# Graph attention layer on eight cores: a first stage in a new order, with six low parts made by TensorE

### What is the reference?

```python
def _L0_gnn_ref(node_features, adjacency_matrix, attn_w_src, attn_w_dst, attn_b):
    s_src = jnp.einsum('bnh,h->bn', node_features, attn_w_src)
    s_dst = jnp.einsum('bnh,h->bn', node_features, attn_w_dst)
    scores = s_src[:, :, None] + s_dst[:, None, :] + attn_b[0]
    scores = jax.nn.leaky_relu(scores, negative_slope=0.2)
    adj = adjacency_matrix.astype(jnp.float32) + jnp.eye(N, dtype=jnp.float32)[None]
    scores = jnp.where(adj == 0, -jnp.inf, scores)
    attn = jax.nn.softmax(scores, axis=-1)
    return jnp.einsum('bij,bjh->bih', attn, node_features)

h = jnp.maximum(_layernorm(x, axis=-1), 0.0)       # x: (8, 2048, 512) float32
x = x + _L0_gnn_ref(h, adj, ...)                   # adj: (8, 2048, 2048) int32
```

### What does the change do?

The queue of SyncE carries only x. The weight vectors and the bias arrive as single rows on ScalarE's queue, are spread over the partitions by TensorE products with a row of ones, and are copied to their tiles by ScalarE. All adjacency loads of the first block are issued after the fifth to the eighth step of the normalisation (before: the first one after the second step). In the first block ScalarE opens four pairs instead of two. Tiles 4 to 9 of `h_lo` are summed by TensorE (identity times h, minus identity times `h_hi`) and taken from PSUM by ScalarE; VectorE keeps the other ten tiles. The dummy products have 512 columns instead of 128 and are fewer (8, 4, 14 instead of 16, 8, 30). The first `prob_lo` is made ahead of the second pair's scores, and the places of several later steps in the loop move by one or two units.

```diff
-    ACT_OPENS_0 = 2
+    ACT_OPENS_0 = 4
+    PE_LO = [4, 5, 6, 7, 8, 9]
+    DVE_LO = [0, 1, 5, 6, 7]
...
-        for k, at in enumerate((5, 6, 7, 9, 10, 11, 12, 12)):
+        for k, at in enumerate((6, 7, 8, 9, 9, 10, 11, 11)):
...
-        for g, at in enumerate((4, 5, 7, 10)):
+        for g, at in enumerate((4, 6, 7, 9)):
...
-    SUM_S_AT = {1: (0, 1), 2: (K, K + 1, K + 2), 3: (2 * K, 2 * K + 1, 2 * K + 2, 2 * K + 2)}
-    H_LO_AT = {0: 4, 1: 5, 2: 6, 3: 7}
+    SUM_S_AT = {1: (0, 1), 2: (K, K, K + 1), 3: (2 * K, 2 * K, 2 * K + 1, 2 * K + 1)}
+    H_LO_AT = {0: 5, 1: 6, 2: 7}
+    S_AT = {1: 3, 2: 2, 3: 2}
+    FOLD_AT = {1: 4, 2: 3, 3: 3}
+    GATES_AT = {1: 5, 2: 4, 3: 4}
+    SPREAD_S_AT = {1: 9, 2: 7, 3: 7}
+    TURN_AT = {1: 11, 2: 9, 3: 9}
+    SPREAD_GATE_AT = {1: 13, 2: 11, 3: 11}
...  SyncE
                 sp.dma_start(x_sb[:, tiles, :], x_tiles[:, tiles, :]).then_inc(x_loaded[k], 16)
-                if k == 0:
-                    sp.dma_start(w_sb[:, :, :], w_cols).then_inc(columns_loaded, 16)
-                if k == 1:
-                    spread_row(w_dst_b, w_dst, w_dst_loaded)
-            spread_row(bias_b, attn_b, bias_loaded)
-            spread_row(w_src_b, w_src, w_src_loaded)
...  GpSimd
                 norm_scalars(k)
-                if k == 1:
-                    load_adj(0, 0)
-                if k >= K - G + 1:
+                if k >= K - G:
                     load_adj(0, k - (K - G))
...  ScalarE
+            def low_part_of_h(m):
+                act.wait_ge(h_lo_summed, m + 1)
+                nc.scalar.activation(h_lo[:, PE_LO[m], 0:H], acc[1 + m % 4][:, 0:H], ACT.Copy).then_inc(h_lo_by_act, 1)
...
+            act.dma_start(w_row[:, 0, :], w_dst.rearrange("(a h) -> a h", a=1)).then_inc(rows_loaded, 16)
+            act.dma_start(w_row[:, 1, :], w_src.rearrange("(a h) -> a h", a=1)).then_inc(rows_loaded, 16)
+            act.dma_start(bias_row, attn_b.rearrange("(a h) -> a h", a=1)).then_inc(rows_loaded, 16)
+            act.dma_start(w_sb[:, :, :], w_cols).then_inc(columns_loaded, 16)
...
+            act.wait_ge(rows_spread, 1)
+            nc.scalar.activation(w_dst_b[:, :], acc_rest[:, 0:H], ACT.Copy).then_inc(spread_taken, 1)
+            nc.scalar.activation(w_src_b[:, :], turn_ps[:, :, :].rearrange("p w i -> p (w i)"), ACT.Copy).then_inc(spread_taken, 1)
+            nc.scalar.activation(bias_steep[:, :], acc[BANKS - 1][:, 0:1], ACT.Copy, scale=STEEP).then_inc(spread_taken, 1)
...
             high_part_of_h(0)
-            for k in range(ACT_OPENS_0):
-                open_pair(0, k)
-                high_part_of_h(k + 1)
-            for k in range(ACT_OPENS_0 + 1, K - 1):
-                high_part_of_h(k)
-                if k == K - 3:
-                    take_s_row(0)
+            high_part_of_h(1)
+            open_pair(0, 0)
+            open_pair(0, 1)
+            high_part_of_h(2)
+            open_pair(0, 2)
+            open_pair(0, 3)
+            high_part_of_h(3)
+            low_part_of_h(0)
+            low_part_of_h(1)
+            high_part_of_h(4)
+            low_part_of_h(2)
+            low_part_of_h(3)
+            take_s_row(0)
+            low_part_of_h(4)
+            low_part_of_h(5)
             take_gate_row(0)
             for u in range(2):
                 exponentials(u)
                 high_half(u)
+            high_part_of_h(5)
             exponentials(2)
             exponentials(3)
             high_halves(1)
-            high_part_of_h(K - 1)
+            high_part_of_h(6)
+            high_part_of_h(7)
...  VectorE
             sum_dot(10, 0)
+            norm_stats(7)
             sum_dot(11, 0)
-            make_masks(0, 0)
-            norm_stats(7)
             sum_dot(12, 0)
             sum_dot(13, 0)
-            make_masks(0, 1)
+            make_masks(0, 0)
             sum_dot(14, 0)
             sum_dot(15, 0)
             set_s_steep(0)
-            open_pair(0, 2)
+            make_masks(0, 1)
             set_s_lo(0)
-            low_part_of_h(0)
             search(0, 1)
-            open_pair(0, 3)
-            search(0, 2)
-            search(0, 3)
             make_masks(0, 2)
             open_pair(0, 4)
+            search(0, 2)
             open_pair(0, 5)
+            search(0, 3)
             search(0, 4)
             search(0, 5)
-            low_part_of_h(1)
             make_masks(0, 3)
...
             gates(0)
-            low_part_of_h(2)
-            for u in range(2):
-                close_unit(u)
-                score_unit(u)
+            low_part_of_h(0)
+            close_unit(0)
+            score_unit(0)
+            close_unit(1)
+            score_unit(1)
+            low_half(0)
             close_pair(1)
+            low_half(1)
             score_unit(2)
             score_unit(3)
-            low_half(0)
-            low_half(1)
-            low_part_of_h(3)
             make_masks(1, 0)
+            low_part_of_h(1)
...  TensorE
+            def sum_h_lo(m):
+                t = PE_LO[m]
+                pe.wait_ge(h_hi_ready, t // 2 + 1)
...
+                nc.tensor.matmul(acc[1 + m % 4][:, 0:H], ident_f[:, :], h_full[:, t, :], start=True, stop=False)
+                nc.tensor.matmul(acc[1 + m % 4][:, 0:H], minus_ident[:, :], h_hi[:, t, 0:H], start=False,
+                                 stop=True).then_inc(h_lo_summed, 1)
+
             def keep_clock(count):
-                pe.wait_ge(turned_dots_ready, len(TURNED))
                 for _ in range(count):
-                    nc.tensor.matmul(acc[BANKS - 1][:, 0:P], ident_h[:, 0, :], ident_h[:, 0, :], start=True, stop=True)
+                    nc.tensor.matmul(acc[BANKS - 1][:, 0:H], ident_h[:, 0, :], h_hi[:, 0, 0:H], start=True, stop=True)
...
+            for m in range(4):
+                sum_h_lo(m)
             spread_s(0)
+            for m in range(4, len(PE_LO)):
+                sum_h_lo(m)
             pe.wait_ge(searched, K - 3)
-            keep_clock(16)
+            keep_clock(8)
             turn_best(0)
-            keep_clock(8)
+            keep_clock(4)
             spread_gate(0)
-            keep_clock(30)
+            keep_clock(14)
```

More of the change, by code:

```diff
@@ L56, in gnn_layer @@
     for b in range(2, Q):
-        for k, at in enumerate((5, 6, 7, 9, 10, 11, 12, 12)):
+        for k, at in enumerate((6, 7, 8, 9, 9, 10, 11, 11)):
             SEARCH_AT[b, k] = K * (b - 2) + at
-    MASK_AT = {(1, g): g - 1 for g in range(G)}
+    MASK_AT = {(1, g): g - 1 for g in range(1, G)}
     for b in range(2, Q):
-        for g, at in enumerate((4, 5, 7, 10)):
+        for g, at in enumerate((4, 6, 7, 9)):
             MASK_AT[b, g] = K * (b - 2) + at
-    SUM_S_AT = {1: (0, 1), 2: (K, K + 1, K + 2), 3: (2 * K, 2 * K + 1, 2 * K + 2, 2 * K + 2)}
-    H_LO_AT = {0: 4, 1: 5, 2: 6, 3: 7}
+    SUM_S_AT = {1: (0, 1), 2: (K, K, K + 1), 3: (2 * K, 2 * K, 2 * K + 1, 2 * K + 1)}
[6 more added lines that the diff above has]
+    SPREAD_GATE_AT = {1: 13, 2: 11, 3: 11}
     with ExitStack() as ctx:
@@ L91, in gnn_layer @@
         dot_junk = sb("dot_junk", [P, 2, H], BF16)
-        bias_b = sb("bias_b", [P, 1], F32)
         bias_steep = sb("bias_steep", [P, 1], F32)
@@ L112, in gnn_layer @@
         score = sb("score", [P, 2, 2, C], F32)
+        w_row = score[0:1, 0, :, :]
+        ones_row = score[0:1, 1, 0, 0:P]
+        bias_row = score[0:1, 1, 1, 0:1]
         prob = sb("prob", [P, 2, 2, C], F32)
@@ L120, in gnn_layer @@
         ident_h = sb("ident_h", [P, 1, P], F16)
+        minus_ident = sb("minus_ident", [P, P], F16)
         minus_half = sb("minus_half", [P, T, 2], F32)
@@ L130, in gnn_layer @@
         columns_loaded = sem("columns_loaded")
-        w_dst_loaded = sem("w_dst_loaded")
-        w_src_loaded = sem("w_src_loaded")
-        bias_loaded = sem("bias_loaded")
+        rows_loaded = sem("rows_loaded")
+        rows_spread = sem("rows_spread")
+        spread_taken = sem("spread_taken")
         x_loaded = [sem(f"x_loaded{k}") for k in range(K)]
@@ L138, in gnn_layer @@
         consts_ready = sem("consts_ready")
-        CONSTS = 3
+        CONSTS = 4
+        minus_ident_ready = sem("minus_ident_ready")
         ones_column_ready = sem("ones_column_ready")
-        bias_scaled = sem("bias_scaled")
         stats_raw = sem("stats_raw")
@@ L149, in gnn_layer @@
         h_hi_ready = sem("h_hi_ready")
-        h_lo_ready = sem("h_lo_ready")
+        h_lo_by_dve = sem("h_lo_by_dve")
+        h_lo_summed = sem("h_lo_summed")
+        h_lo_by_act = sem("h_lo_by_act")
         h_turn_done = sem("h_turn_done")
@@ L252, in wait_product, with wait_h_lo @@
                 eng.wait_ge(unit_done, T * (b + 1))
+        def wait_h_lo(eng, t):
+            if t in PE_LO:
+                eng.wait_ge(h_lo_by_act, PE_LO.index(t) + 1)
+            else:
+                eng.wait_ge(h_lo_by_dve, DVE_LO.index(t // 2) + 1)
         def rest_at(w):
@@ L262, in _ @@
         def _(sp):
-            def spread_row(held, given, loaded):
```

(72 more changed lines are left out.)

### What did one profiled run look like?

The page is one execution under the profiler, slowest core; times in us unless marked ns, Lnnn a source line. Parts: engine busy times, 40 slices in busy tenths (PEclk is TensorE's granted clock), DMA queues, the critical chain, the costliest instruction groups (busy, mean ns, idle before and its releaser), DMA issues.

```text
span 241.6 us, 4557 instructions; the slowest of 8 cores (237.0 to 241.6 us)
## 1 busy us (share of the span) xinstructions
PE 203.1 (84%) x1738; PEld 122.2 (51%) x1738; DVE 187.7 (78%) x331; ACT 138.7 (57%) x198; POOL 23.3 (10%) x56
## 2 busy tenths in 40 slices
PE   0369831374999499999999999999999999999993
PEld 0269731262555255555555555555555555555551
DVE  2247967989999996979999886999996499952105
ACT  2257669228887866736679864566975435444000
POOL 1355692000000000000000000000000000000000
PEclk9999999996799959999999999999999999999999
DMA  6798479999970405002200000220000022000004
GB/s 131 178 325 226 97 107 151 151 176 166 175 124 1 90 0 87 3 0 90 87 5 0 0 3 0 90 87 3 1 3 0 0 90 88 3 0 3 0 0 174
DMA packets 7381, 17.59 MB, mean 73 GB/s; under 512 B 960, under 2 KB 960, under 8 KB 7360
## 3 DMA queue, kind: packets, MB, share of 16 engines
q0 software_dynamic: 2304, 8.39, 21.5%
q1 hardware_dynamic: 5056, 8.92, 11.8%
HBM read 21.50 MB, written 4.19 MB: 106 GB/s over the span
## 4 chain that ended last, share of the span: by engine, by line
PE 63%; DVE 19%; issue 6%; DMA 5%; ACT 3%; POOL 2%; SPq 1%; DVEq 1%; ACTq 0%; POOLq 0%
PE acc L768 18%; PE acc L767 18%; PE acc L769 18%; DMA x_sb<-in_x 5%; DVE h_lo L480 3%; PE acc_rest L784 2%; PE acc_rest L780 2%; PE acc_rest L782 2%; DVE best L514 2%; DVE prob_lo L595 2%; DVE score L581 2%; DVE mask L492 2%; DVE dot_junk L474 2%; DVE stats L456 1%; DVE gated L568 1%
## 5 line engine op out<-in xcount | busy, mean ns | idle before, releaser
L767 PE MATMUL acc<-h_hi,prob_hi 128*128 128x460 f16 x256 | 93.1, 364 | 3.6 <-DVE prob_lo L588 3.6
L768 PE MATMUL acc<-h_lo,prob_hi 128*128 128x460 f16 x256 | 93.2, 364 | 0.0
L769 PE MATMUL acc<-h_hi,prob_lo 128*128 128x460 f16 x256 | 93.2, 364 | 0.0
L387 ACT ACTIVATE prob<-score,dots 128x512 f32<-128x512 f32 x64 | 44.0, 720 | 43.0 <-DVE score L581 42.8
L581 DVE SCALAR_TENSOR_TENSOR score<-s_row,d_steep,gated 128x512 f32<-128x512 f32 x64 | 45.4, 749 | 1.5
L595 DVE SCALAR_TENSOR_TENSOR prob_lo<-prob,prob_hi 128x1024 f16<-128x1024 f32 x31 | 37.8, 1220 | 7.2 <-ACT prob_hi L402 7.2
L402 ACT ACTIVATE prob_hi<-prob 128x1024 f16<-128x1024 f32 x31 | 32.8, 1057 | 13.6 <-PE acc L769 11.4
L769 PEld LDWEIGHTS acc<-h_hi,prob_lo 128*128 128x128 f16 x256 | 25.2, 99 | 26.0 <-issue 1.9
L767 PEld LDWEIGHTS acc<-h_hi,prob_hi 128*128 128x128 f16 x256 | 25.1, 98 | 23.2 <-DVE prob_lo L588 3.8
L768 PEld LDWEIGHTS acc<-h_lo,prob_hi 128*128 128x128 f16 x256 | 25.1, 98 | 19.3 <-issue 1.2
L349 ACT ACTIVATE open_d<-mask,dots 128x512 f16<-128x512 f16 x44 | 28.7, 707 | 0.4 <-issue 0.4
(11 more groups left out here) (57 smaller groups left out, 169.4 us busy)
## 6 DMA issues: line engine op xcount, KB each, us to landing
mask<-in_adj POOLq DMA_DIRECT2D x16, 512.0 KB, 11.7
x_sb<-in_x SPq DMA_DIRECT2D x8, 512.0 KB, 12.7
out<-x_sb SPq DMA_DIRECT2D x16, 256.0 KB, 2.1
w_dst_b<-in_w_dst SPq DMA_DIRECT2D x1, 256.0 KB, 9.5
w_src_b<-in_w_src SPq DMA_DIRECT2D x1, 256.0 KB, 14.3
w_sb<-in_w SPq DMA_DIRECT2D x1, 4.0 KB, 3.2
bias_b<-in_b SPq DMA_DIRECT2D x1, 0.5 KB, 14.6
```

The costliest lines, as they stand in the source:

```text
L387: nc.scalar.activation(prob[:, q % 2, half, :], score[:, q % 2, half, :], ACT.Exp, bias=dots[:, j, 0:1]).then_inc(prob_ready, 1)
L767: nc.tensor.matmul(out_main, p_hi, hi[:, 0:MAIN], start=start, stop=False)
L768: nc.tensor.matmul(out_main, p_hi, lo[:, 0:MAIN], start=False, stop=False)
L769: last = nc.tensor.matmul(out_main, p_lo, hi[:, 0:MAIN], start=False, stop=stop)
```

### How long did it take before?

| what | value |
|---|---|
| median of 3 runs | 243.04 us (242.72 to 243.89) |
| profiled execution, its own time | 243.45 us |
| span of its slowest core (core 3) | 241.6 us |
| spans of all cores | 237.0 to 241.6 us |
| PE busy | 203.1 us (84%) |
| DVE busy | 187.7 us (78%) |
| ACT busy | 138.7 us (57%) |
| POOL busy | 23.3 us (10%) |

### What was expected?

Ahead of the first product a chain through x, VectorE, GpSimd and ScalarE was taken to bound the kernel, from then on TensorE. Sum: 243.0 - 6.5 - 2 - 1.5 - 4 = 229 us, range 223 to 236.

### Faster or slower?

The kernel now needs 1.8% more time.

| | before | after |
|---|---|---|
| median, 4 runs each | 242.94 us (242.72 to 243.89) | 247.47 us (246.74 to 247.99) |
| ratio, 95% interval | | 1.018 (1.015 to 1.021) |
| span of the slowest core in the profiled execution | 241.6 us (core 3) | 245.8 us (core 5) |
| PE / DVE / ACT busy | 203.1 / 187.7 / 138.7 us | 215.9 / 184.2 / 145.7 us |

The changed kernel is 1.8% slower. Three lines of its page answer to the slices shown of before; a slice is now 6.15 us.

A forecast was written before the change was run, and what follows sets the result against it.

The forecast's parts named there:

- First stage: Start to s terms: VectorE fed with x almost from 4.3 us on, s terms near 28.5 us, 6.5 us gained.
- Search: Behind the s terms: two `h_lo` and two opens leave VectorE, four opens on ScalarE set the pace, 2 us gained.
- First product: At TensorE's first product: `prob_lo` put ahead of the second pair's scores starts it 1.5 us sooner.
- Full clock at the first unit: First unit at 2.4 GHz, not half, saves 2.7 us; short waits at units 2 to 8 give most back.
- The wait for `s_lo` and the slow stretch behind it: At unit 8: the 3.04 us wait and 6 us at 1.2 GHz behind it mostly go, 4 us gained.
- The forecast's own way to a slower time: x no sooner, later adjacency loads hold up masks, new waits drop the clock for many units: 246 us; chance slower 0.03.

### Why was the prediction wrong?

The forecast was 229 us, 14 less than before; measured were 247.5, 4.5 more. It had the right steps from the turn of the first block's maxima to the end of that block. It had the first stage too large, missed a wait behind the search, and had no term at all for the second to fourth block, and no reason for that; there the kernel lost more than the stretch ahead had won. Without that loss the time would be near 236.5 us (243.0 less the 6.5 won up to there, an estimate), still above the forecast and its range of 223 to 236 us.

**The main cause: the s row's read was left behind when its spread and its user were moved.** The change makes the spread of the s row of the third and fourth block one unit earlier (unit 7 instead of 8 of the block before) and the turn of the maxima one unit earlier (9 instead of 10). Between the two ScalarE has to copy the row out of PSUM, and its copy kept its old place, behind the exponentials of the pair at k = 4, which wait for VectorE's scores. In the changed kernel the spread starts at 123.38 us, ScalarE idles for 2.00 us and copies at 130.69, and TensorE, which wants to turn at 129.27, waits 2.14 us; the same happens at 179 us. With that one copy put one pair earlier and nothing else changed, the kernel took 240.95 us instead of 247.47: both waits were gone, the two units at each turn took 5.49 us, as before the change, not 7.8 to 9.5, and all units from 16 on took 7.9 us less than on the slowest core of the changed kernel. With only the new places of those two blocks put into the kernel before, it took 250.0 us instead of 243.0, with the same two waits (1.96 and 2.14 us). Before the change TensorE had no wait behind the first block. The forecast left it at that: it has no step for the moved numbers, and so did not ask whether the copy between the two had moved with them.

**What each such wait costs.** The wait of 2.14 us is the same on all cores, but on some of them the clock falls behind it. Here are the stretches around it on core 5, the slowest, and then on core 0 (length, PE busy, granted clock, DMA share, GB/s):

```profile
130.00:132.00 2.00, 0.59 (x9) 0.86 0.00 0
132.00:134.00 2.00, 2.00 (x17) 0.50 0.00 0
134.00:136.00 2.00, 2.00 (x13) 0.79 0.00 0
```

```profile
128.00:130.00 2.00, 0.48 (x15) 1.00 0.00 0
130.00:132.00 2.00, 2.00 (x20) 1.00 0.00 0
132.00:134.00 2.00, 2.00 (x22) 1.00 0.00 0
```

On core 5 the granted clock goes to 0.50, 1.2 GHz, and the two units take 9.43 us; on core 0 it stays at 1.00, 2.4 GHz, and they take 7.79, against 5.49 before. So 2.3 us are the wait and what goes with it, and some 1.6 more the clock. At the third block's turn two of the eight cores paid for the clock, at the fourth block's four. Core 5 paid both times. The Trainium skill tells of these two levels and says that the gate's watch runs freely and does not start with the kernel ("TensorE: Matmul & The Clock Gate", What's actually happening); by that, equal waits can come out either way, and the trace agrees with 7.79 beside 9.43 us.

**First stage, from the start to the s terms: 6.5 us forecast, 2.6 measured on the slowest cores (35.15 to 32.58 us), 1.9 in the median over the cores.** The step that failed is the pace: the forecast took VectorE, fed with x almost from 4.3 us on, with some 20 us of work and some 4 for the round through GpSimd and ScalarE. x did come early: the DMA engines are idle from 18 to 24 us, so all of it was there. But three others stand nearly level. ScalarE waited until 10.97 us for the spread weight rows, so VectorE's first dot came at 16.74. GpSimd made its scalars and an adjacency issue in rounds of some 3 us from 19.1 to 30.2 us without a pause. TensorE's turned tiles took 2.45 us each. Putting ScalarE's copies later brought the s terms only 0.4 us forward; putting all statistics ahead of the dots brought the last scalars 4.3 us forward and the s terms 1.4, since TensorE's chain then ended last.

**Search: 2 us forecast, 1.2 measured, then lost at a wait that was not seen.** From the s terms to the end of the fold the time went from 14.1 to 12.9 us in the median; VectorE idled for 2.63 us for ScalarE's opens, which the forecast had named as the pace. But before the change the turn followed the fold at once, and now it comes 2.9 us later: TensorE still has low parts of h to sum, and then eight wide dummy products. The forecast counted the low parts as work taken from VectorE, and not as work ahead of the turn in TensorE's queue. Without those eight products the kernel took 245.28 us, 2.2 less, and units 0 to 9 ran as fast; the turn then stood right behind the last low part, 1.0 us behind the fold. So search and turn together were not 2 us shorter but 1.6 longer. No run left the low parts alone with VectorE.

**First product, with the first `prob_lo` made ahead of the second pair's scores: 1.5 us forecast, 2.1 measured.** From the turn to the first product the time went from 8.2 to 6.2 us in the median. This step held.

**Full clock at the first unit, mostly given back by short waits at units 2 to 8: held, with the largest wait at unit 1.** The first unit took 2.95 us instead of 5.56. Then TensorE waited 2.08 us for `prob_lo` within unit 1, and units 1 and 2 took 4.89 and 4.32 us, with a granted clock of 0.54 from 63 to 65 us. Of 5.3 us ahead at unit 1, 1.3 were left at unit 3.

**The wait for `s_lo` and the slow stretch behind it: 4 us forecast, 5.4 measured.** The lead grew from 1.32 us at unit 7 to 6.68 at unit 10. This step held.

**Sum.** On the slowest cores: 6.46 us won up to unit 16, 14 forecast; 10.62 lost behind it, none forecast; together 4.2 slower, the difference of the two spans (241.6 and 245.8 us). With the third and fourth block's places put back as before, the kernel took 239.94 us, so the rest of the change, first stage, first block and the second block's places, is worth 1.2% against the kernel before. The copy of the s row alone accounts for 7.9 of the 10.62 us. The other 2.7 are 1.4 in unit 21, where TensorE waits 1.20 us for a `prob_lo`, 0.8 in the step from the first to the second unit of the second block, of which 0.3 are a wait for VectorE's taking the first block's rest columns, and 0.5 in unit 37, with a wait of 0.38 us for a `prob_lo`. With the places put back, the two waits for `prob_lo` are gone, but one of 1.5 us for a gate comes in their place. With only the new places in the kernel before, unit 21 has no such wait, so it takes these places together with the rest of the change; why VectorE is late there stays open. The forecast's own way to a slower time, 246 us, does not explain the loss: x came sooner, neither VectorE nor ScalarE waited for a mask, and the new waits that cost most were not near the first product but at the turns of the third and fourth block.

### What carries over to other kernels?

When a step is moved in a hand-placed schedule, follow its result over every engine to its user, and move the copy in the middle too: an engine that works in order leaves a ready row lying while it waits for something else, and here one copy in an old place cost 6.5 us of 247.47. Work given to an engine that has idle time is free only if nothing in its queue behind it is on the path. A gain ahead of the steady part says little until each later stretch has been asked for new waits; a table of the starts of all units, before and after, shows them.

### What did the runs show of the hardware?

- The same wait of 2.14 us on the same program left the granted clock at 1.00 on some cores and was followed by 0.50 on others (two of eight the first time, four the second), which made two units 7.79 or 9.43 us long. The slowest of eight cores is the one that decides, so such a wait costs the metric more than it costs a core in the median.
- The column of the granted clock did not show every slow stretch. From 38 to 42 us the changed kernel has 1.00 there, yet a pair of the float32 products of 512 columns took 1.91 us, and 1.02 us from 43.2 us on; before that stretch TensorE had idled for 5.95 us. Where the first work behind a long idle is read, the durations tell more than the column.
- Taking the eight wide dummy products away left units 0 to 9 at 31.9 us on all cores. The float32 products ahead of the turn and the dummies behind it still stood; how many of those are needed was not tried.
